# Stacking the high and low parts of the values in one stationary tile, with a new order of the copies in an attention and feed-forward kernel

### Which function is being tuned?

```python
B, S, D, H, DH = 8, 256, 256, 16, 64
def attention(x, ctx, mask, wq, wk, wv, wo, bo):
    q = (x @ wq).reshape(b, n, H, DH).transpose(0, 2, 1, 3)
    k = (ctx @ wk).reshape(b, j, H, DH).transpose(0, 2, 1, 3)
    v = (ctx @ wv).reshape(b, j, H, DH).transpose(0, 2, 1, 3)
    sim = jnp.einsum('bhid,bhjd->bhij', q, k) * SCALE
    sim = jnp.where(mask[:, None, None, :], neg, sim)
    attn = jax.nn.softmax(sim, axis=-1)
    out = jnp.einsum('bhij,bhjd->bhid', attn, v)
    return out.transpose(0, 2, 1, 3).reshape(b, n, INNER) @ wo + bo
a = attention(x, x, tgt_mask, ...);          x = layernorm(x + a, ...)
a = attention(x, enc_output, src_mask, ...); x = layernorm(x + a, ...)
```

### Which lines change?

Values are kept unpadded in one tile, `v_stack`, with the high part of a head in 64 columns and its low part in the 64 columns behind. One matmul with this tile as the stationary operand multiplies the probabilities by both parts; it is done for the low and for the high part of the probabilities, so a product takes two matmuls in place of three, and the term low by low is now included. The partitions 0 to 63 of the bank then hold the product with the high values, the partitions 64 to 127 that with the low values, and the two heads lie beside each other in the bank. ScalarE copies the lower half out (`cross_of_pair`), VectorE adds it to the upper half (`join_pair`), and the joined rows are split into high (ScalarE) and low (now GpSimd) one pair later. ScalarE does the exponentials of both heads in one run, then the high part of the projections, then those of the probabilities; VectorE's order follows.

```diff
-        VP = at("vpad_hi", 120 * KB, [P, 2, ST, HG, P], F32R), at("vpad_lo", 128 * KB, [P, 2, ST, HG, P], F32R)
+        VS = at("v_stack", 120 * KB, [P, 2, ST, HG, 2, DH], F32R)
+        cross, joined = at("cross", 128 * KB, [DH, 2, S]), at("joined", 130 * KB, [P, 2, S])
...
+            def lo_of_pair(i):                                    # GpSimd
+                pool.wait_ge(o_hi, i + 1)
+                wait(pool, out_done, i - 3)
+                pool.tensor_tensor(OT[1][:, i % 4, :], joined[:, i % 2, :], OT[0][:, i % 4, :].bitcast(F32),
+                                   ALU.subtract).then_inc(o_lo, 1)
...
                     normalise(i + 1, 0)
                     normalise(i + 1, 1)
+                if i >= 2:
+                    lo_of_pair(i - 2)
                 split_late(i)
...
             def attend(i):                                        # TensorE
                 g, p = i // 2, i % PAIRS
                 pe.wait_ge(pj_lo, EVENT[("v", g)] + 1)
-                wait(pe, o_lo, i)
+                wait(pe, joined_ready, i)
                 for h in range(2):
                     pe.wait_ge(t_lo, 2 * i + h + 1)
                     for j in range(ST):
-                        last = product(pe, ps_pv[:, 0:S], tuple(v[:, g % 2, j, 2 * (i % 2) + h, :] for v in VP),
-                                       tuple(x[:, i % 2, h, j, :] for x in PT), h == 0 and j == 0, h == 1 and j == ST - 1)
+                        v = VS[:, g % 2, j, 2 * (i % 2) + h, :, :].rearrange("p s d -> p (s d)")
+                        for x in (PT[1], PT[0]):
+                            last = pe.matmul(ps_pv[:, h * S:(h + 1) * S], v, x[:, i % 2, h, j, :], start=h == 0 and j == 0 and x is PT[1],
+                                             stop=j == ST - 1 and x is PT[0], skip_group_check=True)
                 last.then_inc(pv_done, 1)
...
                 if kind == "v":                                   # ScalarE, hi_of_bank
-                    if k == 0:
-                        act.wait_ge(pad_ready, 2)
                     wait(act, pv_done, 2 * (k - 1))
-                    for odd in range(2):
-                        last = act.activation(vpad_half(VP[0], k, odd), v_half(bank, odd), ACT.Copy)
+                    last = act.activation(v_part(k, 0), v_rows(bank), ACT.Copy)
...
+            def cross_of_pair(i):                                 # ScalarE
+                act.wait_ge(pv_done, i + 1)
+                act.activation(flat(cross[:, :, :]), ps_pv[DH:P, :], ACT.Copy).then_inc(cross_ready, 1)
+
             def hi_of_pair(i):
-                act.wait_ge(pv_done, i + 1)
+                act.wait_ge(joined_ready, i + 1)
                 wait(act, out_done, i - 3)
-                act.activation(OT[0][:, i % 4, :], ps_pv[:, 0:S], ACT.Copy).then_inc(o_hi, 1)
+                act.activation(OT[0][:, i % 4, :], joined[:, i % 2, :], ACT.Copy).then_inc(o_hi, 1)
...
                 if i + 1 < NPAIR:                                 # ScalarE, order within a pair
                     exps(i + 1, 0)
-                hi_of_probs(i, 0)
-                if i + 1 < NPAIR:
                     exps(i + 1, 1)
                 if i + 2 < NPAIR:
                     hi_of_bank(("qk", i + 2))
+                hi_of_probs(i, 0)
                 hi_of_probs(i, 1)
+                if i >= 2:
+                    hi_of_pair(i - 2)
                 if i >= 1:
-                    hi_of_pair(i - 1)
+                    cross_of_pair(i - 1)
...
-            def lo_of_pair(i):                                    # VectorE
-                dve.wait_ge(o_hi, i + 1)
-                dve.tensor_tensor(OT[1][:, i % 4, :], ps_pv[:, 0:S], OT[0][:, i % 4, :].bitcast(F32),
-                                  ALU.subtract).then_inc(o_lo, 1)
+            def join_pair(i):
+                dve.wait_ge(cross_ready, i + 1)
+                wait(dve, o_lo, i - 1)
+                for h in range(2):
+                    last = dve.tensor_tensor(joined[h * DH:(h + 1) * DH, i % 2, :], ps_pv[0:DH, h * S:(h + 1) * S], cross[:, h, :], ALU.add)
+                last.then_inc(joined_ready, 1)
...
-            for vp in VP:
-                dve.memset(vp[:, :, :, :, :].rearrange("p a b c d -> p (a b c d)").bitcast(F32), 0.0).then_inc(pad_ready, 1)
...
                 if i + 1 < NPAIR:                                 # VectorE, order within a pair
                     invert_sums(i + 1, 0)
-                lo_of_probs(i, 0)
-                if i + 1 < NPAIR:
                     invert_sums(i + 1, 1)
                 if i + 2 < NPAIR:
                     lo_of_bank(("qk", i + 2))
+                lo_of_probs(i, 0)
                 lo_of_probs(i, 1)
                 if i >= 1:
-                    lo_of_pair(i - 1)
+                    join_pair(i - 1)
                 late_hi_pieces(i)
```

More of the change, by code:

```diff
@@ L257, in fused @@
         WB = [(W["k"], W["v"], tuple(t[:, :, :, :, :].rearrange("p a b c d -> p (a b c d)") for t in PT)),
-              (W["q"], W["o"], tuple(t[:, :, :, :, :].rearrange("p a b c d -> p (a b c d)") for t in VP))]
+              (W["q"], W["o"], (at("w3b_hi", 120 * KB, [P, WCOLS], F32R), at("w3b_lo", 128 * KB, [P, WCOLS], F32R)))]
         x2, normed = (stage[:, k * TT * D:(k + 1) * TT * D].rearrange("p (t d) -> p t d", d=D) for k in range(2))
@@ L295, in fused @@
         const_in, mask_in = sem("const_in"), sem("mask_in")
-        id_ready, pad_ready, half_ready, mask_ready = sem("id_ready"), sem("pad_ready"), sem("half_ready"), sem("mask_ready")
+        id_ready, half_ready, mask_ready = sem("id_ready"), sem("half_ready"), sem("mask_ready")
         first_in = {(k, q): sem(f"first_{k}{q}") for k in KINDS for q in range(GROUPS)}
@@ L308, in fused @@
         t_done, t_hi, t_lo = sem("t_done"), sem("t_hi"), sem("t_lo")
-        pv_done, o_hi, o_lo = sem("pv_done"), sem("o_hi"), sem("o_lo")
+        pv_done, cross_ready, joined_ready, o_hi, o_lo = (sem(n) for n in ("pv_done", "cross_ready", "joined_ready", "o_hi", "o_lo"))
         out_done, out_used = sem("out_done"), sem("out_used")
@@ L704, in _ @@
                     affine_output(u - 1)
+            lo_of_pair(NPAIR - 2)
+            lo_of_pair(NPAIR - 1)
             for i in range(NPAIR, NPAIR + 4):
@@ L987, in _, with v_part, v_rows @@
                     down(step, range(FC))
[L989 to L994, removed]
+        def v_part(g, s):
+            return VS[:, g % 2, :, :, s, :].rearrange("p t h d -> p (t h) d")
+        def v_rows(bank):
+            return bank[:, :].rearrange("p (a d) -> p a d", d=DH)
         def flat(ap):
@@ L1107, in weight_hi @@
                     act.activation(hi, src, ACT.Copy).then_inc(w_hi, 1)
+            hi_of_pair(NPAIR - 2)
             gelu_dense(0)
+            cross_of_pair(NPAIR - 1)
             hi_of_pair(NPAIR - 1)
@@ L1194, in lo_of_bank @@
                 if kind == "v":
-                    for odd in range(2):
-                        last = dve.tensor_tensor(vpad_half(VP[1], k, odd), v_half(bank, odd),
-                                                 vpad_half(VP[0], k, odd).bitcast(F32), ALU.subtract)
+                    last = dve.tensor_tensor(v_part(k, 1), v_rows(bank), v_part(k, 0).bitcast(F32), ALU.subtract)
                 elif kind == "qk":
@@ L1408, in _ @@
                     input_stats(u + 1)
-            lo_of_pair(NPAIR - 1)
             late_hi_pieces(NPAIR + 1)
+            join_pair(NPAIR - 1)
             lo_of_hidden(0)
```

### What does the profiler show before the change?

How to read it: one execution, slowest core, us unless ns; L and a number is a source line. 1 busy time by engine, 2 the same in 40 slices (tenths; PEclk the granted TensorE clock), 3 DMA queues, 4 the chain that set the end, 5 groups by cost and what they waited for, 6 DMA issues and landing times.

```text
span 1404.9 us, 32853 instructions
## 1 busy us (share of the span) xinstructions
PE 1354.6 (96%) x11598; PEld 1304.6 (93%) x11598; DVE 966.5 (69%) x2677; ACT 814.9 (58%) x2212; POOL 530.4 (38%) x913
## 2 busy tenths in 40 slices
PE   4999999999999999999999989999989999999979
PEld 3899999999998999999999989999989999999978
DVE  5777877777787777777777775444337777777724
ACT  3666666666666766676666655442236666665612
POOL 3644534444466443443443577673410000000040
PEclk8999999999999999999999999999989999999989
DMA  5060000000000004000000100100315666656421
GB/s 172 2 245 16 16 2 17 17 1 17 24 1 24 24 2 174 24 10 16 24 24 1 32 24 24 46 24 1 128 47 194 209 211 199 200 194 203 135 75 54
DMA packets 65185, 100.30 MB, mean 71 GB/s; under 512 B 4736, under 2 KB 53504, under 8 KB 65024
## 3 DMA queue, kind: packets, MB, share of 16 engines
q1 hardware_dynamic: 63488, 94.00, 20.1%
q0 software_dynamic: 1536, 4.20, 0.9%
HBM read 81.93 MB, written 16.25 MB: 70 GB/s over the span
## 4 chain that ended last, share of the span: by engine, by line
PE 88%; POOL 5%; DVE 2%; issue 2%; ACT 2%; another core or an unknown queue 1%; DVEq 0%; ACTq 0%; POOLq 0%
PE ps_pj L47 10%; PE ps_pj L48 10%; PE ps_pj L49 10%; PE ps_t L797 8%; PE ps_s L787 7%; PE ps_pv L47 6%; PE ps_pv L48 6%; PE ps_pv L49 6%; PE ps_s L47 4%; PE ps_aux L47 4%; PE ps_aux L48 4%; PE ps_aux L49 4%; PE ps_s L49 4%; PE ps_s L48 4%; PE ps_t L830 1%
## 5 line engine op out<-in xcount | busy, mean ns | idle before, releaser
L555 POOL TENSOR_SCALAR probs<-probs,inv 128x256 f32<-128x256 f32 x512 | 240.5, 483 | 390.4 <-DVE inv L1227 390.1
L1028 ACT ACTIVATE probs<-scores,nb 128x256 f32<-128x256 f32 x512 | 254.9, 499 | 227.8 <-DVE nb L1217 213.2
L1217 DVE CUSTOM_DVE_ANT_0 scores<-ps_s,maskf 128x256 f32<-128x256 f32 x512 | 187.0, 421 | 65.7 <-PE ps_s L787 64.5
L1231 DVE TENSOR_TENSOR probs_t_lo<-ps_t,probs_t_hi 128x512 fp32r<-128x512 f32 x256 | 175.6, 686 | 13.7 <-ACT probs_t_hi L1035 2.5
L1089 ACT ACTIVATE gelu<-ps_pj 128x512 f32<-128x512 f32 x92 | 54.9, 598 | 202.5 <-PE ps_pj L49 179.0
L1277 DVE TENSOR_TENSOR ps_s<-ps_s,gelu 128x512 f32<-128x512 f32 x92 | 64.4, 700 | 140.1 <-PE ps_s L49 122.2
L797 PE MATMUL ps_t<-ident,probs 128*128 128x128 f32 x1024 | 143.0, 282 | 12.4 <-POOL probs L555 12.4
L1035 ACT ACTIVATE probs_t_hi<-ps_t 128x512 fp32r<-128x512 f32 x256 | 148.1, 578 | 3.2 <-PE ps_t L797 3.2
L47 PE MATMUL ps_pv<-probs_t_hi,vpad_lo 128*128 128x256 f32 x512 | 145.6, 284 | 0.0
L48 PE MATMUL ps_pv<-probs_t_lo,vpad_hi 128*128 128x256 f32 x512 | 145.4, 284 | 0.0
L49 PE MATMUL ps_pv<-probs_t_hi,vpad_hi 128*128 128x256 f32 x512 | 145.4, 284 | 0.0
(11 more groups left out here) (228 smaller groups left out, 4704.9 us busy)
## 6 DMA issues: line engine op xcount, KB each, us to landing
raw<-in_L_ffn_W SPq DMA_DIRECT2D x45, 1024.0 KB
slot_rows<-hin SPq DMA_DIRECT2D x5, 768.0 KB, 7.8
xin<-slot_rows SPq DMA_DIRECT2D x15, 256.0 KB, 6.1
slot_out<-hin SPq DMA_DIRECT2D x15, 256.0 KB, 5.9
rows<-in_x SPq DMA_DIRECT2D x8, 256.0 KB, 2.7
after_self<-rows SPq DMA_DIRECT2D x8, 256.0 KB, 2.1
rows<-after_self SPq DMA_DIRECT2D x8, 256.0 KB, 2.7
cin<-in_ctx SPq DMA_DIRECT2D x8, 256.0 KB, 3.0
```

Source lines behind the costliest of these rows:

```text
L555: last = pool.tensor_scalar(PR[:, h, t, :], PR[:, h, t, :], inv[:, h, t:t + 1], 1.0, ALU.mult, ALU.mult)
L1028: last = act.activation(PR[:, h, t, :], SM[:, h, t, :], ACT.Exp, bias=nb[:, h, t:t + 1], scale=-1.0, accum_out=sums[:, h, t:t + 1])
L1217: last = dve.tensor_tensor_reduce(SM[:, h, t, :], ps_s[h][:, t * S:(t + 1) * S], maskf[:, i // PAIRS % 2, :], -SCALE, -LOWEST, ALU.add, AL ...
L1231: dve.tensor_tensor(flat(PT[1][:, i % 2, h, :, :]), ps_t[h][:, :], flat(PT[0][:, i % 2, h, :, :]).bitcast(F32), ALU.subtract).then_inc(t_l ...
```

### How fast was the old version?

| what | value |
|---|---|
| time, median of 3 runs (lowest, highest) | 1406.12 us (1403.82, 1406.94) |
| the profiled execution: its time; its span in the profile | 1406.71 us; 1404.9 us |
| TensorE matmul busy | 1354.6 us (96%) |
| VectorE busy | 966.5 us (69%) |
| ScalarE busy | 814.9 us (58%) |
| GpSimd busy | 530.4 us (38%) |
| chain that ended last, TensorE's share | 88% |

### What was predicted before the run?

TensorE (6.37 - 0.48 = 5.9 us a pair) and a ScalarE-VectorE loop (5.8 us) nearly tie; with 0.2 us of extras, about 6.15 us a pair, some 26 us gained over 128 pairs: 1380 us, 1352 to 1404 in 8 of 10 cases.

### Did it help?

New time over old: 1.0187, so slower.

The changed kernel takes 1432.36 us (median of 8 runs, 1431.02 to 1433.47) against 1406.24 us before (1403.82 to 1406.94): a ratio of 1.0187, 95% interval 1.0176 to 1.0198. It is slower by 26 us; 1380 us were forecast. The profiled execution has a span of 1429.6 us.

The account below looks back on a forecast made before the run.

Parts of the forecast that it names:

- TensorE set the pace: In the 128 head pairs of both attention layers, TensorE's matmuls make nearly the whole chain of waits, 6.37 us a pair.
- four matmuls of 0.12 us fewer a pair: 4 of 12 probability-times-value matmuls leave TensorE's chain: 0.48 us a pair, 61 us over 128 pairs if nothing else became slow.
- a loop through ScalarE and VectorE: From first exponential through copies, additions and next masked maximum: 3.42 + 0.3 + 0.58 + 0.7 + 0.81 = 5.8 us a pair.
- ScalarE's stretch from the first exponential to the copy of the pair: Loop term on ScalarE, first exponential to start of the last copy: 3.42 us without a gap, kept by the new order.
- the masked maximum with 0.81: Loop term on VectorE: from the start of the next masked maximum to the next exponential, 0.81 us.
- The 0.3: Loop term on ScalarE: the copy of the pair, about 0.3 us to the next start.
- The 0.58: Loop term on ScalarE: the new cross copy, about 0.58 us, like the copy of the probabilities.
- The 0.7: Loop term on VectorE: the two additions, about 0.7 us together, each priced like the 415 ns subtraction going to GpSimd.
- The residual sums and statistics inside the loop: Residual sums and row statistics, 10.2 + 14.9 us in 113 pairs, lose their slack inside the loop: 0.2 us a pair.
- The new order of the exponentials: Running both exponentials first on ScalarE brings the query-key parts earlier, which the shorter period needs; no size given.
- GpSimd's extra subtraction: The subtraction moved to GpSimd fits into its idle time; no cost given.
- The way to the other side: Copies, additions and handovers cost 0.5 us more: loop 6.5 us a pair, 17 us more, about 1423 us; slower 0.12.

### Why was the prediction wrong?

The main cause, shown by moving one piece: the change puts two additions on VectorE behind the cross copy, ScalarE's new copy of one half of the bank, and ahead of the next pair's masked maximum, the VectorE instruction for which the next exponentials wait. This closes a loop of 6.17 us a pair through ScalarE and VectorE. Every further piece that stands in it counts in full, which makes 6.55 us on average, against 6.37 us before: 0.18 us x 128 pairs is 23 of the 26 us lost. With nothing but the additions moved behind the masked maxima the kernel took 1401.59 us in place of 1432.36.

- That TensorE set the pace before, and that four matmuls of 0.12 us fewer a pair would spare 0.48 us, was right. With the additions moved and TensorE's product of probabilities and values moved behind the projections, passes of 5.75 us appear in the trace, the sum of TensorE's pieces without the four matmuls, and the kernel takes 1383.04 us against 1406.24 before. That is 23 us of the 61 that the four matmuls make over 128 pairs; other passes of that run wait for the low parts of the next rows, and one of them takes 7.06 us.
- That a loop through ScalarE and VectorE stands close behind was right, and its pieces were the right ones. The step that failed is its size: 5.8 us were forecast, 6.17 measured. ScalarE's stretch from the first exponential to the copy of the pair was exact (3.42 forecast, 3.41 measured), as was the masked maximum with 0.81. The copy of the joined pair took 0.44 us in place of 0.3, the cross copy 0.63 in place of 0.58, the additions 0.88 in place of 0.7. The 0.3 had no row behind it: the copy lasts 418 ns, since it now reads SBUF in place of PSUM (376 before), and the cross copy behind it starts only when it has ended. The 0.58 was the length of a copy of the probabilities, without the handover to VectorE. The 0.7 was less than two subtractions of 415 ns, but the two additions overlap neither with each other nor with the maximum behind them.
- VectorE's side of the loop was not reckoned at all: from the high part of the projections through VectorE's low parts to the additions. It is 6.08 us: with the cross copy put ahead of the copy of the pair on ScalarE, and nothing else changed, the kernel still took 1421.74 us. A loop over two engines has to be summed along both.
- The residual sums and statistics inside the loop were put at 0.2 us a pair and the whole at 6.15. Above the 6.17 us of a short pass the average holds another 0.38 us. An estimate from the rows gives 0.26 us to these pieces (14 sums of 0.60 us and 19 pairs of statistics of 1.06 us in 110 pairs); the rest was not taken apart. Before, VectorE had waited 65.7 us for the scores ahead of its masked maxima, and there was room for such pieces; now it waits 3.7 us.
- The new order of the exponentials neither helped nor hurt: alone, in the kernel before, 1408.03 us (ratio 1.0006, 0.9997 to 1.0016), and with the old order put back under the stacked values 1430.34 us.
- GpSimd's extra subtraction did fit into its idle time: no wait of the output projections for it is among TensorE's waits, and VectorE's masked maxima take 421 ns as before. It plays no visible part.
- The way to the other side that the prediction named, copies and additions 0.5 us above their price and 1423 us, is in kind what happened, and "slower" was given 0.12. The pieces cost 0.37 us more, and the work that only some passes hold made up the rest. With 5.8 us for the loop and 5.9 for TensorE, a price list that is 6% off turns the sign; the range had to reach over 1406 us.

What stays open: how far the long passes that remain with additions and product both moved, such as the one of 7.06 us, could be shortened was not tried, nor was a variant in which the two additions overlap. Why the copies and additions do not overlap with their neighbours is argued below from the rows, not shown by a run.

### What carries over to other kernels?

When work leaves the engine that sets the pace and comes back as small pieces on other engines, write down every closed path through the engines' fixed orders, along each engine, and add the handovers: with two paths within a few per cent of each other the saving cannot be forecast from one of them. What counts is where a new piece stands in the order: ahead of the piece that feeds the next round it costs its whole length, behind it only what its own consumer waits for. And once a loop binds, all occasional work on it (statistics, residuals) is paid for in full.

### What did the runs show of the hardware?

In the changed kernel two additions of 417 ns in a row took 0.85 us, and the masked maximum started 0.03 us after them. Two subtractions of the same length (mean 418 ns) in the kernel before overlapped, as its timeline shows:

```profile
501.30 0.75 DVE L1196 TENSOR_TENSOR vpad_lo<-ps_pj,vpad_hi 128x256 fp32r<-128x256 f32 x2
```

One difference is that the first addition writes partitions 0 to 63, the second 64 to 127, and the maximum starts at partition 0 again. Twice about 0.1 us is about what the additions cost above their forecast, 0.88 us against 0.7. The Trainium skill, "VectorE: DVE Perf Modes", section "Two Vector instructions with no wait between them", gives as a model that an instruction whose output starts in another group of 32 partitions than the one before in that memory is held until all earlier ones have finished. The trace agrees with it (0.85 against 0.75 us for two); no run here isolates it.

ScalarE's rows have the same look. Where its copies read PSUM from partition 0 one behind the other, the next starts 0.10 us before the one ahead has ended (503.66 + 0.58 against 504.14 in the kernel before). The cross copy reads PSUM from partition 64: it starts 0.03 us after the copy of the joined pair has ended, and the copy to `v_stack`, which reads PSUM from partition 0 again, 0.03 us after the cross copy (331.25 against 330.63 + 0.59). With the cross copy put ahead, it starts 0.02 us after the copy of the probabilities, and the copy of the joined pair, which reads SBUF, does overlap with it, by 0.10 us. So most of the 0.14 us that the copy of the pair cost above its forecast is overlap that it lost to the cross copy behind it. No run isolates this either.

The copy of a pair to its high part, from the groups of ScalarE (100 to 820 us) in the kernel before, where it reads PSUM, and in the changed one, where it reads SBUF:

```profile
L1040 ACT ACTIVATE heads_t_hi<-ps_pv 128x256 fp32r<-128x256 f32 x113 | 42.5, 376 | 0.4 <-PE ps_pv L49 0.4
```

```profile
L1054 ACT ACTIVATE heads_t_hi<-joined 128x256 fp32r<-128x256 f32 x110 | 45.9, 418 | 0.0
```

It is 42 ns slower from SBUF. The Trainium skill, "VectorE: DVE Perf Modes", section "The TRN2 errata — SBUF-src ops pay a fixed extra latency per instruction", has 224 cycles of fixed cost for ScalarE from SBUF and 172 from PSUM; at the 1.2 GHz that it gives for ScalarE, the 52 cycles between them are an estimate of 43 ns. The trace agrees.
